# Selective scan and mixture of experts: split float32r first layers in both halves, weights split in place, sums by pairs of chunks, four experts left for the middle

**Profiler page.** One profiled execution on the slowest core, in us unless ns is written; L12 is line 12 of the kernel. 1 busy time (PEld: TensorE's weight loads), 2 busy tenths in 40 slices (PEclk: granted clock), 3 DMA queues, 4 the chain that ended last, 5 costly groups with the idle time before them and its releaser, 6 DMA issues.

```text
span 257.4 us, 3735 instructions; the slowest of 8 cores (251.4 to 257.4 us)
## 1 busy us (share of the span) xinstructions
PE 184.4 (72%) x1062; PEld 160.3 (62%) x1062; DVE 205.4 (80%) x403; ACT 156.1 (61%) x444; POOL 118.8 (46%) x129
## 2 busy tenths in 40 slices
PE   1780007007070899966999999899999988999993
PEld 1350005005050698853887878787998877999992
DVE  2566495999799894998779999999996777688664
ACT  2459689879778755456186977687544853333330
POOL 4101464839894935250378579796974200000000
PEclk9998555757568555775699999999999999999998
DMA  6208997899999924940034172330000000000000
GB/s 154 78 22 104 253 277 182 194 284 270 279 295 230 238 81 135 271 145 4 11 93 165 63 224 33 84 108 24 20 4 0 0 3 20 0 3 1 4 0 20
DMA packets 14484, 28.16 MB, mean 109 GB/s; under 512 B 3424, under 2 KB 9472, under 8 KB 14464
## 3 DMA queue, kind: packets, MB, share of 16 engines
q1 hardware_dynamic: 13424, 26.92, 38.9%
q10 hardware_dynamic: 1040, 1.01, 1.6%
HBM read 27.52 MB, written 0.41 MB: 108 GB/s over the span
## 4 chain that ended last, share of the span: by engine, by line
PE 32%; issue 21%; POOL 20%; DVE 12%; DMA 8%; ACT 3%; SPq 3%; POOLq 0%; DVEq 0%; ACTq 0%
POOL Bt L460 7%; PE y_sum L562 6%; POOL Ct L474 6%; POOL S L507 5%; DMA Ct<-bc_rows 5%; PE y_sum L614 4%; PE f L590 3%; PE e L614 3%; DVE e L986 3%; PE f L579 2%; PE f L584 2%; PE f L580 2%; SPq L376 2%; DVE f L986 1%; DMA X<-in_x 1%
## 5 line engine op out<-in xcount | busy, mean ns | idle before, releaser
L562 PE MATMUL y_sum<-Ct,y_order 128*128 128x256 f32 (+1 forms) x200 | 50.4, 414 | 50.7 <-DVE Ct L996 50.6
L767 ACT ACTIVATE e<-CC,absA 128x128 f32<-128x128 f32 x217 | 65.6, 354 | 22.4 <-DVE Ct L996 19.3
L562 PEld LDWEIGHTS y_sum<-Ct,y_order 128*128 128x128 f32 x200 | 40.6, 253 | 57.2 <-DVE Ct L996 31.9
L986 DVE TENSOR_TENSOR_SCAN e<-DD,e 128x774 f32<-128x774 f32 (+1 forms) x34 | 63.6, 1871 | 0.3
L474 POOL TENSOR_TENSOR Ct<-Ct,IV 128x384 f32<-128x384 f32 (+1 forms) x40 | 42.1, 1055 | 32.1 <-ACT IV L783 32.1
L460 POOL TENSOR_TENSOR Bt<-Bt,U 128x384 f32<-128x384 f32 (+1 forms) x39 | 41.1, 1056 | 20.9 <-DMA Bt<-bc_rows 20.9
L590 PE MATMUL f<-h2T,WE 128*128 128x256 f32 x144 | 40.8, 409 | 0.0
L840 ACT ACTIVATE S<-f,WE 128x256 f32<-128x256 f32 x36 | 15.0, 470 | 24.3 <-PE f L584 24.3
L590 PEld LDWEIGHTS f<-h2T,WE 128*128 128x128 f32 x144 | 27.0, 208 | 2.5
L614 PE MATMUL y_sum<-WE,HID 128*128 128x128 f32 x208 | 27.7, 276 | 0.2 <-DVE HID L1082 0.2
L614 PEld LDWEIGHTS y_sum<-WE,HID 128*128 128x128 f32 x208 | 26.4, 192 | 1.4 <-issue 0.4
(11 more groups left out here) (191 smaller groups left out, 302.7 us busy)
## 6 DMA issues: line engine op xcount, KB each, us to landing
WE<-in_wexp SPq DMA_DIRECT2D x18, 386.0 KB, 9.7
Bt<-bc_rows SPq DMA_DIRECT2D x5, 768.0 KB, 6.2
Ct<-bc_rows SPq DMA_DIRECT2D x5, 768.0 KB, 7.3
Bt<-bc_rows SPq DMA_DIRECT2D x4, 896.0 KB, 10.2
Ct<-bc_rows SPq DMA_DIRECT2D x4, 896.0 KB, 11.3
GR<-gate_rows SPq DMA_DIRECT2D x12, 128.0 KB, 3.4
Bt<-bc_rows SPq DMA_DIRECT2D x2, 384.0 KB, 8.8
Ct<-bc_rows SPq DMA_DIRECT2D x2, 384.0 KB, 10.9
```

The lines of the kernel that those rows point to most:

```text
L562: last = mm(YSA[:, cols], y_order[:, :], Ct[step % CRING][:, j * TB + cols.start:j * TB + cols.stop], start=first and j == 0, stop=False, ...
L767: last = A(eb(i)[:, j * SEG + 1:(j + 1) * SEG].rearrange("p (t w) -> p t w", w=2), c, ACT.Exp, scale=absA[:, n0 + j:n0 + j + 1])
L986: own(V.tensor_tensor_scan(e, DD[i % 2][:, 0:n * SEG], e, 0.0, ALU.subtract, ALU.min))
```

**Timings so far.**

| what | value |
| --- | --- |
| median of 3 runs | 257.6 us (255.72 to 258.9) |
| the profiled execution | 259.25 us; span of its slowest core 257.4 us |
| spans of the 8 cores | 251.4 to 257.4 us |
| busy: PE, DVE, ACT, POOL | 184.4, 205.4, 156.1, 118.8 us |
| granted TensorE clock, 60 to 90 / 90 to 115 / 115 to 140 us | 0.67 / 0.64 / 0.77 of full speed |
| the same, 140 to 230 us | 1.00 |
| PE, DVE busy from 206.2 to 254 us (47.8 us) | 45.0, 35.28 us |

**Task.**

```python
h = layernorm(x) * (1 + ca) + sa
xc, z = split(h @ in_proj_w.T + in_proj_b)
xs = silu(conv4(xc))                          # depthwise, 4 taps
B, C = xs @ B_w.T + B_b, xs @ C_w.T + C_b     # 32 states
dt = clip(softplus(xs @ dt_w.T + dt_b), 0.001, 0.2)
for t in range(512):                          # state: 128 channels x 32
    state = clip(state * exp(dt[t] * A) + dt[t] * B[t] * xs[t], -10, 10)
    y[t] = einsum(C[t], state)                # sum over the 32 states
out = (y * silu(z)) @ out_w.T + out_b + h
x = x + ga * (ln_g * layernorm(out) + ln_beta)
h2 = layernorm(x) * (1 + cb) + sb
gates = softmax over the top 2 of h2 @ Wg     # 16 experts, others 0
y = sum_e gates[e] * ((silu(h2 @ W1[e] + b1[e]) * (h2 @ W11[e] + b11[e])) @ W2[e] + b2[e])
y += shared expert (hidden width 512)         # held as two more experts of width 256
x = x + gb * y
```

**Patch.** Both halves' first layers become three float32r terms (high weight by high input, low weight by high input, high weight by low input); half 0 keeps its bias matmuls. All 18 weights are split during the units: five in half 0 (every second unit from the tenth), the rest in half 1, one per unit; every high part is copied by ScalarE and every low part subtracted by GpSimd, the low part written over the weight itself. The high parts of the last nine lie where tensors of the early stages were. The y sums are made over two chunks at a time (128 columns) within their step, and only the last chunks of a half one at a time. `ub` stands ahead of `prod` and `wc` in a unit. The first step's rows are loaded whole, its inverses are made whole, and three inverses of the second step are made in unit 0. Half 0's experts begin two units later, and four of them, where it was two, come after the last unit. In half 1's gating the search for the two largest stands behind the first expert. Its core:

```diff
-DEDICATED, LOWS = 4, [0, 0, 0, 1, 3]
+AHEAD = 3
+OWN_HOME, SPLIT0 = 9, 5
+LATER = 2
...
     def sums(u):
 
         step, k = divmod(u, KC)
-        out = []
-        if k == 0 and step and step % NG == 0:
-            out += [("ysum_last", u - 1)]
-        elif k and step % NG == NG - 1:
-            out += [("ysum_part", u - 1)]
-        if step % NG:
-            out += [("ysum", (step - 1, j)) for j in share(SIZES[(step - 1) % NG], k)]
-        return out
+        if k < 2 and (step == 0 or step % NG == 0):
+            return [("ysum", (step - 1, range(SIZES[-1]), 3, 4))] if step and k == 0 else []
+        of = step - 1 if k < 2 else step
+        n = SIZES[of % NG]
+        out = [("ysum", (of, range(n // 2) if k % 2 == 0 else range(n // 2, n), 2 - k // 2 * 2, 4 - k // 2 * 2))]
+        return out + [("ysum", (of, range(n), 2, 3))] * (k == 3 and step % NG == NG - 1)
...
+        if u == 1:
+            out += [("ub", 2), ("ub", 3)]
+        elif u != 2 and u + 1 < NU:
+            out += [("ub", u + 1)]
...
-            out += [("inv", (step + 1, j)) for j in (share(n, k) if step else range(n * max(k - 1, 0) // (KC - 1), n * k // (KC - 1)))]
+            out += [("inv", (step + 1, j)) 
+                    for j in (share(n, k) if step else range(AHEAD + (n - AHEAD) * max(k - 1, 0) // (KC - 1) * (k > 0),
+                                                             AHEAD + (n - AHEAD) * k // (KC - 1)))]
...
-        beside = {0: [("inv0", 0), ("inv0", 1), ("inv0", 2)], 4: [("store_rows", 1), ("load_bias", 0)], 6: [("soft", 1)],
+        beside = {0: [("inv", (0, j)) for j in range(SIZES[0])] + [("inv", (1, j)) for j in range(AHEAD)], 4: [("store_rows", 1), ("load_bias", 0)], 6: [("soft", 1)],
...
+        if u % 2 == 0 and 0 <= u // 2 - 5 < SPLIT0:
+            beside = beside + [("hi", u // 2 - 5), ("lo", u // 2 - 5)]
         items += unit(u, beside)
     first = [([], [("gate_y", 0), ("mid0", 0)]),
              ([("warm", 6), ("mid1", 0)], [("mid2", 0), ("warm", 6)]),
-             ([("mid3", 0), ("logits", 0), ("h1", 0), ("h1", 1)], [("mid4", 0), ("act1", 0), ("act1", 1)]),
+             ([("mid3", 0), ("logits", 0), ("h1", 0), ("h1", 1)], [("low_h2", 0), ("mid4", 0), ("mid4b", 0), ("act1", 0), ("act1", 1)]),
...
-    x, split = 0, 0
+    x = 0
     for u in range(HALF, NU):
         v = u - HALF
         weights = [("load_w", w)] if w < NE else []
         w += len(weights)
+        if SPLIT0 + v < NE:
+            weights = weights + [("hi", SPLIT0 + v), ("lo", SPLIT0 + v)]
         if v < len(first):
             items += unit(u, weights + first[v][0], None, first[v][1], [("norm2", 0)] * (v == 2))
+        elif v < len(first) + LATER:
+            items += unit(u, weights)
         else:
-            beside = list(weights)
-            if v >= 8 and v % 3 == 0 and split < DEDICATED:
-                beside += [("hi", split), ("lo", split)]
-                split += 1
-            items += unit(u, beside, x, last=u == NU - 1)
+            items += unit(u, weights, x, last=u == NU - 1)
             x += 1
-    items += [("prod", NU - 1), ("ysum_last", NU - 1), ("gate_y", 1), ("res", 1)]
-    rest = [[("hid", y)] + [("h11", y + 1)] * (y + 1 < NE) + [("second", y)] for y in range(x, NE)]
+    items += [("prod", NU - 1)] + sums(NU) + [("gate_y", 1), ("res", 1)]
+    rest = [[("hid", y)] + [("h11", y + 1)] * (y + 1 < NE) + [("second", y)] + q(y + 2) * (y + 2 < NE)
+            + h1(y + 4) * (y + 4 < NE) for y in range(x, NE)]
...
-        if j < 3:
-            items += [("hi", e) for e in range(DEDICATED + 5 * j, min(DEDICATED + 5 * j + 5, NE))]
-        items += [("lo", e) for e in range(DEDICATED + LOWS[j], DEDICATED + LOWS[j + 1])]
...
+    after = {NE: [("mid4b", 1)], NE + 1: [("mid5", 1), ("fin", 0)]}
     for y in range(NE, NB * NE):
-        items += second_half(y) + [("fin", 0)] * (y == NE + 1)
+        items += second_half(y) + after.get(y, [])
...
+        W1H = [sb(f"W1H{e}", 2 * H, F32R) for e in range(OWN_HOME)]
+        with ExitStack() as early:
+            def once(name, cols, parts=P):
+                return early.enter_context(nc.sbuf_tensor(name, [parts, cols], F32))
+
+            Wall = once("WE", NE * WE)
+            W = [Wall[:, k * WE:(k + 1) * WE] for k in range(NE)]
+            wmod_sb, sgn, mag = once("wmod_sb", 6 * D), once("sgn", 2 * D), once("mag", 2 * D)
+            Xn, hT, XC = once("Xn", T), once("hT", T), once("XC", T + KW - 1)
+            XS, DT, C0, BC = once("XS", T), once("DT", T), once("C0", T), once("BC", T, 2 * N)
+
+        Wlow = sb("WL", NE * WE, F32R)
+        W1L = [Wlow[:, e * WE:e * WE + 2 * H] for e in range(NE)]
+        W1H = [t[:, :] for t in W1H + [sb(f"W1H{e}", 2 * H, F32R) for e in range(OWN_HOME, NE)]]
...
-            for part in range(2):
-                first_rows(0, Bt[0], part).then_inc(b_loaded[0] if part else s("b_first"), 16)
-                first_rows(N, Ct[0], part).then_inc(c_loaded[0] if part else s("c_first"), 16)
-            for i in range(1, BRING):
+            for i in range(BRING):
                 rows(i, 0, Bt[i]).then_inc(b_loaded[i], 16)
                 rows(i, N, Ct[i]).then_inc(c_loaded[i], 16)
...
-                elif what == "lo" and i < DEDICATED:
+                elif what == "lo":
                     pool.wait_ge(s("hi_ready"), i + 1)
-                    gp.tensor_tensor(W1L[i][:, :], W[i][:, 0:2 * H], W1H[i][:, :].bitcast(F32), ALU.subtract
-                                     ).then_inc(s("lo_ready"), 1)
+                    gp.tensor_tensor(W1L[i], W[i][:, 0:2 * H], W1H[i].bitcast(F32), ALU.subtract).then_inc(s("lo_ready"), 1)
...
+                part = [slice(c0 + m * P, c0 + (m + 1) * P) for m in range(MH)]
+                pe.wait_ge(s("lo_ready"), e + 1)
                 if b == 0:
-                    pe.wait_ge(w_loaded[e], 16)
-                part = [slice(c0 + m * P, c0 + (m + 1) * P) for m in range(MH)]
-                if b:
-                    if e < DEDICATED:
-                        pe.wait_ge(s("lo_ready"), e + 1)
-                    else:
-                        pe.wait_ge(s("lod_ready"), e - DEDICATED + 1)
                     for m in range(MH):
-                        mm(to[m], W1H[e][:, part[m]], h2H[:, :], start=m == 0, stop=False, skip_group_check=True)
-                        mm(to[m], W1L[e][:, part[m]], h2H[:, :], start=False, stop=False, skip_group_check=True)
-                    if x == NE:
-                        pe.wait_ge(s("h2L_ready"), 1)
-                    for m in range(MH):
-                        last = mm(to[m], W1H[e][:, part[m]], h2L[:, :], start=False, stop=m == MH - 1, skip_group_check=True)
-                    return last
+                        mm(to[m], brows[1 if c0 else 0][0:KB, :], bsel[0:KB, e * MH + m:e * MH + m + 1].broadcast_to([KB, TB]),
+                           start=m == 0, stop=False, skip_group_check=True)
                 for m in range(MH):
-                    mm(to[m], brows[1 if c0 else 0][0:KB, :], bsel[0:KB, e * MH + m:e * MH + m + 1].broadcast_to([KB, TB]),
-                       start=m == 0, stop=False, skip_group_check=True)
+                    mm(to[m], W1H[e][:, part[m]], h2H[:, :], start=b > 0 and m == 0, stop=False, skip_group_check=True)
+                    mm(to[m], W1L[e][:, part[m]], h2H[:, :], start=False, stop=False, skip_group_check=True)
+                if e == 0 and c0 == 0:
+                    pe.wait_ge(s("h2L_ready"), b + 1)
                 for m in range(MH):
-                    last = mm(to[m], W[e][:, part[m]], h2T[b][:, :], start=False, stop=m == MH - 1, skip_group_check=True)
+                    last = mm(to[m], W1H[e][:, part[m]], h2L[:, :], start=False, stop=m == MH - 1, skip_group_check=True)
...
+                    step, states, k0, k1 = i
+                    pe.wait_ge(s("prod_done"), KC * step + k1)
+                    new = step % NG == 0 and k0 == 0
+                    if step == 0 and new:
                         pe.wait_ge(s("dtv_ready"), 2)
                         pe.wait_ge(s("bc_ready"), 2)
-                    elif i == (NG, 0):
+                    elif new:
                         pe.wait_ge(s("yg_done"), 1)
-                    last = y_sum(step, range(j, j + 1), slice(0, TB), step % NG == 0)
-                    if j == SIZES[step % NG] - 1:
-                        last.then_inc(s("ysum_done"), 1)
-                elif what == "ysum_part" or what == "ysum_last":
-                    step, k = divmod(i, KC)
-                    pe.wait_ge(s("prod_done"), i + 1)
-                    last = y_sum(step, range(SIZES[step % NG]), slice(k * CHUNK, (k + 1) * CHUNK), False)
-                    if what == "ysum_last":
+                    last = y_sum(step, states, slice(k0 * CHUNK, k1 * CHUNK), new)
+                    if k1 == KC and states[-1] == SIZES[step % NG] - 1:
                         last.then_inc(s("ysum_done"), 1)
...
                     if i:
```

(102 more changed lines are left out.)

1 line of the change is left out of this document (removed).

**Outcome.** Slower: a run takes 4.4% more time than it did.

The changed kernel took 268.65 us (median of 4 executions, 268.52 to 268.79), the kernel before 257.26 us beside it: 1.0442 times as long, with a 95% interval of 1.0375 to 1.0508, or 11.4 us more. The spans of its cores are 262.3 to 266.5 us.

A forecast was written before the change was run, and what follows sets the result against it. VectorE and GpSimd were taken to bound the kernel in turns through the scans, then TensorE alone for the last 50 us. Terms -3 -3 -1.4 -2 -2.7 +1.5 +3 were summed to some -7 us: 250.5 us, between 244 and 258.

The forecast's parts named there:

- The y sums: On the chain, 12 of the 48 quarter-width y-sum instructions, 0.25 us each, would go: 3 us gained.
- GpSimd's subtractions: Units with subtraction and gate: GpSimd work of 4.6 us against 4.07 between scans; about 3 us lost over seven units.
- the strongest way to a slower kernel: Between the halves: subtractions ahead of two reciprocal roots, longer stretch 3 us more, 261 us; slower overall given 0.11.
- The four experts in the middle: Between the loops: two experts' pairs come back where fillers run and late splits vanish; 1.5 us lost.
- Starting the experts two units later: Scan loop: hides the 5.8 us gate-row wait, perhaps 2 us, and removes two experts' VectorE pairs, 2.7 us.
- The start of the first half: At step borders: three inverses made earlier and the next scan's operand put ahead give back about 3 us.
- A first layer with its bias: Five first layers on the chain: three float32r terms instead of float32's 1.71 us save 0.3 each, some 1.4 us.

**Why the prediction was wrong.**

I had forecast 250.5 us and a range of 244 to 258; 268.65 us was measured. Two costs were mis-sized, and one gain was none. Of the other gains, one was larger than forecast, one was there only on the two slowest cores, and one does not show in the time. (The sum also has two small slips: its terms add up to -7.6 us, and the four operations of GpSimd in a unit to 4.68 us, not 4.6.)

**The main cause: GpSimd's subtractions, forecast at 3 us, cost 11.1.** With the 18 subtractions left out and all else kept, the kernel took 257.57 us, as long as the kernel before (ratio 1.0000, 0.9962 to 1.0037). The step that failed is the price that I set on a fuller GpSimd. I had taken only the excess of its work in a unit over the distance of two scans (4.6 against 4.07 us), for the seven units of the second half that have both a subtraction and an expert's gate, and called part of it hidden. That distance is the one of the last units; the seven units stood 4.40 to 4.48 us apart in the kernel before. So the excess itself is small: at units 29 to 31 the scans came 5.05, 4.66 and 4.68 us apart, against 4.46 to 4.47 without the subtractions, 1.0 us in all. Most of the cost came from two things that the sum did not have:

- A GpSimd without gaps stops VectorE in another way than by late results. From 142 to 165 us it was busy for 22.80 of 23 us, and in that stretch came a seed, the product of 128x6 elements that starts a unit's scan from the saved state, with two operands both in SBUF. It took 4.69 us and ended with GpSimd's next gap. With that seed made a copy of one SBUF operand, and GpSimd as dense as before, it took 0.15 us and the kernel 264.56 us: 4.1 us of the 11.1 were this one small instruction.
- The subtractions also cost where GpSimd had slack on average, because each stands in GpSimd's order, waits there for ScalarE's copy of the high part, and holds up what stands behind it. At unit 14 one waited 1.94 us and then took 1.27 us, ahead of multiplies that VectorE needed, and the scan came 2.43 us later than without it. At unit 22, in the normalization between the halves, one waited 1.31 us ahead of a reciprocal root, and the scan came 0.98 us later. That subtractions would stand ahead of the two reciprocal roots of that normalization I had named only as the strongest way to a slower kernel, with 261 us, and had not put into the sum. How much of the 11.1 us belongs to the waits for the copies and how much to the subtractions' own time no run separates.

The Trainium skill, "SBUF — State Buffer", section "Who interferes with whom", says that a VectorE instruction with two SBUF inputs contends with GpSimd instructions that read SBUF, and that one with at most one SBUF input, outside VectorE's two-port modes, does not. The runs agree: 4.69 us with two, 0.15 us with one. The Trainium skill, "SBUF — State Buffer", section "SBUF: two separate sides", says that whichever of the two starts first gets the shared ports for the whole instruction. Here VectorE waited over four GpSimd instructions that followed one another closely, so the measurement goes further than that sentence.

**The four experts in the middle, forecast at 1.5 us, lengthened their stretch by 5.9.** The first layer of the second half began 19.19 us after the last scan. With two experts there and the first half's experts begun two units earlier, as before the change, it began after 13.29 us, and the kernel took 264.68 us, 4.0 less; where the subtractions were out as well it took 251.02 us instead of 257.57. I had taken the stretch for one that is filled with idle fillers. It is a chain of small operations of VectorE and GpSimd, in which each further expert puts its two 0.68 us operations and its gate. And the 12 filler instructions (six matmuls) were not displaced but moved behind the input's low part: without them the kernel took 266.58 us, 2.1 less.

**Starting the experts two units later, forecast to give 4.7 us in the scan loop, gave nothing.** From the scan of unit 13 to the last it took 127.1 us with the later start and 126.7 without; with the subtractions out, 115.9 and 114.6. GpSimd's wait for the gate rows did go, and unit 24 became 2.6 us shorter, but VectorE then idled for 5.10 us at unit 25, where it was 1.92 us with the earlier start. ScalarE's exponentials for that unit start at 124.63 us, behind the activations of the third and fourth experts and its DMA issues, an order that the later start left as it was. At unit 28 VectorE waited another 1.39 us for ScalarE's exponentials.

**The other gains were real only in part.** The start of the first half was forecast at 3 us: scan 5 began 5.6 us earlier (39.93 against 45.52) and scan 13 5.9 us, and the stretch from the first scan to scan 13 is shorter on all eight cores (median 46.5 against 52.7 us). Which of its edits gave this no run separates. The y sums were forecast at 3 us: VectorE's wait for them fell from 3.20 to 0.57 us, but only two of the eight cores had waited so long, the slowest two, and the others 0 to 1.25 us. A first layer with its bias, at a granted clock of 0.50 (1.2 GHz) in both kernels, fell from 2.13 to 1.70 us, 2.2 us of TensorE's time over the five, where 1.4 was forecast. In the kernel's time this does not show: units 22 to 25, where those layers run, take 27.4 us in the kernel before and 27.6 with both costs out (medians of eight cores). With subtractions and late experts both out, the kernel took 251.02 us beside 258.32 for the kernel before (ratio 0.9716, 0.9676 to 0.9756). That comparison flatters the rest, as the kernel before makes 18 subtractions of its own. It shows some 7 us of gain, which the two costs ate and more. On the median core all of it lies ahead of scan 13: from there to the last scan it takes 114.7 us, and 114.1 in the kernel before.

**What to carry to other kernels.**

An engine whose queue is filled to its end can cost more than the excess of its work: a short instruction that shares something with it may have to wait for its next gap, so look, before adding work to an engine, for what else needs a gap there. Sum an added instruction per place, with the wait that ends last there and its own wait for its input, and not as a mean over the loop: the same subtraction cost 0.6 us or less in most units and 2.4 us in one. Filler work put ahead of a wait must be moved with the wait; when the stretch fills up with real work, the filler is on the path.

**What the runs showed of the hardware that was not expected.**

A VectorE product of 128x6 elements with both operands in SBUF, 0.16 to 0.17 us by itself, waited through four GpSimd instructions on end (1.28, 1.26, 0.99 and 0.99 us) and came through only when GpSimd stopped, on seven of the eight cores. On the one core where it took 0.32 us the span was 1.9 us or more shorter than on every other. In the kernel without the fillers it was again one core of eight, with 0.33 us and a span of 256.7 us beside 260.8 to 264.0. What lets it through there is not shown: on that core, as on the slowest, the product starts 0.29 us ahead of the end of a GpSimd multiply. A smaller case of the same kind stands behind the last scan: two operations with two SBUF operands each took 1.62 us beside a gate on GpSimd and 0.61 us where no gate ran.
